# A decoder's retention rows: queries transposed in blocks on VectorE and placed by 16 transfers, the next x loaded from ScalarE's queue

## The chip, the cores and the metric

One core of a Trainium2 chip runs the whole program. The metric is the device time of one execution in microseconds; the median over runs is compared.

## The reference

Eight sequences of 512 tokens with 512 features go through three residual blocks, each followed by a layer norm without weights:

```
x = layernorm(x + retention(x))            # 8 heads of 64; rotary on half of each head
x = layernorm(x + memory_attention(x))     # 64 memory tokens a sequence, with a mask
x = layernorm(x + ffn(x))                  # 512 -> 2048 -> 512, 4-bit weights plus rank-16 terms
```

Retention takes q, k and v from x by one weight, turns the first 32 features of each head of q and k by position-dependent angles and scales, and forms `(q kT * decay) v` under a causal mask. Each head's result is normalised over all tokens and features of its head, scaled by a weight and a bias, multiplied by `mish(x wgT)` and projected by `wo`. The feed-forward weights are `(code - 7.5) * scale`, one scale for each 64 input features, and a low-rank product is added.

## The kernel before

Five engines run five instruction streams; semaphores alone order them. A matrix product in high precision is three fp32r products, high by high, low by high and high by low; each operand stands as a rounded upper half (ScalarE's copy) and a lower half (a subtraction on VectorE or GpSimd).

Two phases follow one another. The retention phase works row by row (a row is a sequence), and overlaps row b with the projections of row b + 1. `part(b, ret, proj, more)` is called for b = -1 (projections of the first row alone), for 0 to 5 in full (a loop from 1), for 6 (`more` is false: no further x is to be loaded) and for 7 (`last_row`, which also starts the first row's memory attention). In this text the first turn is the passage from b = -1 to b = 0, the second row's timeline is that of b = 1, and the seventh row is b = 6.

In a full part TensorE goes through four pairs of heads: scores of the pair, one chunk of the next row's q/k projection (`project_qk`), the statistics product of the last pair, and the pair's retention product. It then follows the list `THEN_BOTH`, where G is a gate projection, V a value projection, ST a statistics product, L a low-rank product of the weight stock, and T a group of four 128x128 transposes (`transpose_qk`, L898 to L910; even T are queries, odd T keys, of one pair of heads each). At last come four output chunks (`project_out`), with three chunk states (`chunk_state`) between them, and the scores of the next row's first pair. G, V, ST and L alternate between two PSUM banks `pas`, and ScalarE frees them by its copies in the same order (`stage`, L1174 to L1202). Transposed q and k go to PSUM `psc` and are copied by ScalarE to `q_T` and `k_T` (L1179). After the list ScalarE rounds the next x to `x_h` (L1230), and VectorE forms `x_l` (L1244) between the residuals (L1357) and the running state sums (L1346, L1348); the subtraction for quarter c stands in VectorE's order behind residual c.

`x_raw` holds the x that is next to be split. SP loads it at the start of a part, when both halves of the last one are formed, which is some 50 us before ScalarE reads it. SP's further work in a part: it stores the normalised row (`x_tok` to `x1s`), waits for that store, loads `x_tok` with the next row, and then does four turns of the weight stock, `turn(i)`: low-rank piece, codes, scales and the store of an earlier piece to DRAM (`stock.store`). The stock's ScalarE side (`turn`, L1205 on) copies a product, rounds the low-rank piece, and writes the upper half of an earlier piece, for which it waits until the store before has landed. For b = 6 SP loads the first row's x1 into `x_raw` instead of an x.

In the feed-forward phase the memory attention's input is transposed in 32x32 blocks on VectorE (`blocks`, L368), and 16 transfers place the blocks (`place`, L239 to L243): block column j of partition group g goes to partition group j, 128 bytes a piece. The phase's first part (b = -1) computes two up products and one down product of the first row, needs the last row's norm (`row_stats`, `layer_norm`, at the end of VectorE's `last_row`), and a low-rank product of the `Tail`, the last four weight pieces.

```
sp.wait_ge(xs_hi, NK * (b + 1))      # L789, SP: both halves of the last x are formed
sp.dma_start(x_raw, xT[b + 2])       # L797, shortened
act.wait_ge(x_in, 16 * (b + 2))      # L1227, ScalarE
activation(x_h[:, k, :], x_raw[:, k, :], Copy)   # L1230, shortened, for each quarter k
```

Of the kernel before, what the change touches and what calls it, by code (L numbers as in the profile page):

```python
# [29 lines left out]
P = 128  # L30
# [12 lines left out]
Q = 32  # L43
# [9 lines left out]
THEN_BOTH = [("G", 0), ("V", 0), ("ST", 3), ("T", 0), ("T", 1), ("G", 1), ("T", 2), ("V", 1), ("L", 0), ("T", 3),  # L53
             ("G", 2), ("T", 4), ("V", 2), ("L", 1), ("T", 5), ("G", 3), ("T", 6), ("V", 3), ("L", 2), ("T", 7)]
# [90 lines left out]
class Shared:  # L145
# [4 lines left out]
    def __init__(self, nc, stack):  # L150
# [10 lines left out]
        self.x_h, self.x_l = sb("x_h", [P, NK, S], F32R), sb("x_l", [P, NK, S], F32R)  # L161
# [500 lines left out]
def retention_phase(nc, sh, xT, x, ctxT, ctx_in, mask, wqkT, wvgT, woT, gnw, gnb, tab, consts, x1s, qs, ss, ls, wsc):  # L662
    with ExitStack() as stack:
# [47 lines left out]
        init = sem("init")  # L711
        qk_done, v_done, g_done, t_done, s_done = map(sem, ("qk_done", "v_done", "g_done", "t_done", "s_done"))
# [22 lines left out]
        def rotated(b, c):  # L735

            if isinstance(b, int) and b == 0 and c % 2:
                return [y_t[:, n, :].rearrange("p (a h d) -> p a h d", a=2, h=NH) for n in range(2)]
            return rot_a[:, :, :, :], rot_b[:, :, :, :]

        def sync(sp):
# [21 lines left out]
            def part(b, ret, proj, more):  # L763
# [11 lines left out]
                def context_ahead():  # L775
                    sp.wait_ge(t_done, 2 * NP * B)
                    sp.wait_ge(s_done, (NC - 1) * B)
                    memory.load_context(sp, 0, ctxT, ctx_in, mask)
# [10 lines left out]
                if more:  # L789

                    if ret:
                        sp.wait_ge(xs_hi, NK * (b + 1))
                        sp.wait_ge(xs_lo, NK * (b + 1))
                    else:
                        sp.wait_ge(first_hi, NK)
                        sp.wait_ge(first_xlo, NK)
                    sp.dma_start(x_raw[:, :, :], xT[b + 2].rearrange("(k p) t -> p k t", p=P)).then_inc(x_in, 16)  # L797
                if proj and not more:
                    sp.wait_ge(xs_hi, NK * (b + 1))
                    sp.wait_ge(xs_lo, NK * (b + 1))  # L800
                    memory.load_x1(sp, 0, x1s)
                if not proj:
                    stock.store(sp, NB - 1)
                if ret and not (isinstance(b, int) and b == 0):
                    sp.wait_ge(x1_done, b)
                    sp.dma_start(x1s[b - 1].rearrange("(c p) n -> p c n", p=P), x_tok[:, :, :]).then_inc(x1_out, 16)
                    sp.wait_ge(x1_out, 16 * b)
                if ret:
                    sp.dma_start(x_tok[:, :, :], x[b].rearrange("(c p) n -> p c n", p=P)).then_inc(xtok_in, 16)
# [3 lines left out]
                elif proj:  # L813
                    for i in range(NP):
# [12 lines left out]
        def tensor(pe):  # L827
# [5 lines left out]
            def project_qk_first():  # L833
# [4 lines left out]

                for k in range(NK - 1):
# [57 lines left out]
            def transpose_qk(b, t):  # L897

                if t == 0:
# [4 lines left out]
                if t >= 2:  # L904
                    pe.wait_ge(t_read, 2 * NP * b + t - 1)
                p = t // 2
                for c in range(NC):
                    src = qk_tok[:, c, t % 2, 2 * p:2 * p + 2, :].rearrange("p h d -> p (h d)")
                    last = nc.tensor.transpose(psc[t % 2][:, c, :], src, ident)
# [16 lines left out]
            def scores(b, p):  # L926

                if p == 0:
                    pe.wait_ge(t_read, 2 * NP * (b + 1))
# [178 lines left out]
        def scalar(act):  # L1108
# [30 lines left out]
            def last_row(b, order):  # L1139
# [10 lines left out]
                memory.exponentials(act, 0)  # L1150
                stats(1)
# [6 lines left out]
                stock.hi(act, NB - 1, NP - 1)  # L1158
                stats(3)
# [11 lines left out]
            def part(b, ret, proj, more):  # L1171
                order = pass_order(ret, proj)

                def stage(what, i):  # L1174
                    r = b + 1
                    if what == "T":
                        dst = (q_T, k_T)[i % 2]
                        act.wait_ge(t_done, 2 * NP * r + i + 1)
                        nc.scalar.activation(dst[:, i // 2, :], psc[i % 2][:, :, :], ACT.Copy).then_inc(t_read, 1)  # L1179
# [41 lines left out]
                for what, i in then_order(ret, proj):  # L1221
                    stage(what, i)
                    if ret and (what, i) == ("G", 1):
                        norm_pair(b, NP - 1)
                if more:

                    act.wait_ge(x_in, 16 * (b + 2))  # L1227
                    act.wait_ge(g_done, NP * (b + 2))
                    for k in range(NK):
                        nc.scalar.activation(x_h[:, k, :], x_raw[:, k, :], ACT.Copy).then_inc(xs_hi, 1)  # L1230
# [805 lines left out]
```

## Time and profile before

| | |
|---|---|
| median of 3 runs | 1389.31 us (1389.21 to 1389.38) |
| the profiled execution | 1390.93 us, span 1389.1 us, mean granted clock 0.997 |
| TensorE, VectorE, ScalarE, GpSimd busy | 98%, 61%, 34%, 21% |
| chain that ended last | TensorE 92%, DMA 3%, ScalarE 2%, VectorE 2% |
| query and key transposes on TensorE | 256, mean 273 ns |
| DMA, share of 16 engines | 28.9%, mean 86 GB/s |

All times are microseconds from the span's start. A row of a timeline gives the start, the time, the engine, the line of the kernel, the operation, the tiles (written from read) and how many instructions are merged; in brackets stands how long the engine was idle before, and who released it. Matmuls overlap in the pipeline, so the time between two starts is what a product costs, not its own duration. The retention phase reaches to about 632 us, the feed-forward phase from there to the end.

### The profile page before, as it was taken

How to read it: one execution, taken by the hardware profiler on the slowest of the kernel's cores; microseconds unless marked ns; L12 is line 12 of the kernel's file. 1: busy time of each engine (PE TensorE's matmuls, PEld its weight loads, DVE VectorE, ACT ScalarE, POOL GpSimd, SP SyncE). 2: the span in 40 equal slices, each digit the busy share in tenths (PEclk: the TensorE clock that was granted, in tenths of full speed). 3: DMA queues.
4: the chain of work that ended last, by engine and by line, in shares of the span. 5: the costliest groups of instructions: out<-in, count | busy, mean ns of one | idle time of the engine just before them, and what ended most of it. 6: DMA issues, size and time to landing. Idle time of an engine off the chain costs nothing.

```text
span 1389.1 us, 19929 instructions
## 1 busy us (share of the span) xinstructions
PE 1365.9 (98%) x7004; PEld 1121.3 (81%) x7004; DVE 849.8 (61%) x1564; ACT 475.4 (34%) x823; POOL 286.7 (21%) x272
## 2 busy tenths in 40 slices
PE   8999999999999999997999999999999999999998
PEld 6888888888888888876888888888888888888886
DVE  5879787878788787884455344453553544535413
ACT  4415161625344252534322322323223223232221
POOL 3233444443435244423310000000000000000000
PEclk9999999999999999999999999999999999999999
DMA  8012333241413333288403113023031130230100
GB/s 262 27 49 94 127 106 130 72 134 66 143 60 126 104 108 128 80 313 288 121 17 87 31 31 102 0 59 74 17 85 30 30 100 3 47 86 15 46 0 31
DMA packets 177379, 119.03 MB, mean 86 GB/s; under 512 B 128320, under 2 KB 128448, under 8 KB 177344
## 3 DMA queue, kind: packets, MB, share of 16 engines
q1 hardware_dynamic: 177344, 118.57, 28.9%
q8 instruction: 21, 0.34, 0.1%
q14 instruction: 14, 0.11, 0.0%
HBM read 72.40 MB, written 31.46 MB: 75 GB/s over the span
## 4 chain that ended last, share of the span: by engine, by line
PE 92%; DMA 3%; ACT 2%; DVE 2%; issue 1%; SPq 1%; POOL 0%; POOLq 0%; DVEq 0%; ACTq 0%
PE pup L1699 8%; PE pup L1701 8%; PE pdn L1699 8%; PE pdn L1701 8%; PE pdn L1700 8%; PE pup L1700 8%; PE pas L829 4%; PE acc L829 4%; PE pas L831 4%; PE pas L830 4%; PE acc L830 4%; PE acc L831 4%; PE psc L936 2%; PE pret L958 2%; PE pret L829 2%; PE pret L831 2%
## 5 line engine op out<-in xcount | busy, mean ns | idle before, releaser
L1852 DVE TENSOR_TENSOR hid_l<-hid,hid_h 128x512 fp32r<-128x512 f32 x120 | 85.4, 711 | 320.8 <-ACT hid_h L1801 320.6
L1800 ACT ACTIVATE hid<-pup,bup_s 128x512 f32<-128x512 f32 x128 | 88.2, 689 | 490.8 <-PE pup L1701 490.8
L1699 PE MATMUL pup<-x_h,w_h 128*128 128x512 f32 x512 | 203.3, 397 | 1.8 <-DVE x_l L354 1.8
L1701 PE MATMUL pup<-x_l,w_h 128*128 128x512 f32 x512 | 201.5, 393 | 0.0
L1700 PE MATMUL pup<-x_h,w_l 128*128 128x512 f32 x512 | 199.8, 390 | 0.0
L1699 PE MATMUL pdn<-wd,hid_h 128*128 128x512 f32 x480 | 189.2, 394 | 5.3 <-DVE hid_l L1852 5.3
L1701 PE MATMUL pdn<-wd,hid_h 128*128 128x512 f32 x480 | 189.1, 394 | 0.0
L1700 PE MATMUL pdn<-wd,hid_l 128*128 128x512 f32 x480 | 188.8, 393 | 0.0
L1699 PEld LDWEIGHTS pup<-x_h,w_h 128*128 128x128 f32 x512 | 96.2, 188 | 22.4 <-DVE x_tok L1357 2.2
L1701 PEld LDWEIGHTS pup<-x_l,w_h 128*128 128x128 f32 x512 | 96.2, 188 | 22.3
L1700 PEld LDWEIGHTS pup<-x_h,w_l 128*128 128x128 f32 x512 | 96.5, 188 | 21.1
L1334 DVE RECIPROCAL sc_T<-sc_T 128x512 f32<-128x512 f32 x32 | 107.1, 3345 | 9.8 <-ACT sc_T L1202 9.7
L1699 PEld LDWEIGHTS pdn<-wd,hid_h 128*128 128x128 f32 x480 | 90.7, 189 | 25.9 <-DVE hid_l L1852 5.7
L1700 PEld LDWEIGHTS pdn<-wd,hid_l 128*128 128x128 f32 x480 | 90.6, 189 | 20.7
L1701 PEld LDWEIGHTS pdn<-wd,hid_h 128*128 128x128 f32 x480 | 90.5, 189 | 20.6
L829 PE MATMUL acc<-w_h,x_h 128*128 128x512 f32 x224 | 90.7, 405 | 0.5 <-DVE state L1348 0.5
L830 PE MATMUL acc<-w_h,x_l 128*128 128x512 f32 x224 | 87.7, 392 | 0.0
L831 PE MATMUL acc<-w_l,x_h 128*128 128x512 f32 x224 | 87.3, 390 | 0.0
L1979 POOL TENSOR_TENSOR m_rs<-m_ve,half 128x4 f32<-128x4 f32 x7 | 7.1, 1009 | 384.8 <-DVE m_ve L451 384.8
L1801 ACT ACTIVATE hid_h<-pup,bup_s 128x512 fp32r<-128x512 f32 x120 | 81.8, 682 | 0.0
L554 POOL TENSOR_TENSOR pc_l_st<-pc_l_raw,pc_l_st 16x128 fp32r<-16x128 f32 (+1 forms) x56 | 49.4, 883 | 103.7 <-ACT pc_l_st L547 100.6
L1128 ACT ACTIVATE y_t<-pret,ab_b,ab 128x512 f32<-128x512 f32 x32 | 24.8, 775 | 92.3 <-DVE ab_b L1307 92.3
(258 smaller groups left out, 2619.3 us busy)
## 6 DMA issues: line engine op xcount, KB each, us to landing
w_scratch<-pc_hl SPq DMA_DIRECT2D x28, 512.0 KB, 3.6
x_l<-x_blocks SPq DMA_DIRECT2D x224, 64.0 KB, 2.1
x_tok<-in_x SPq DMA_DIRECT2D x8, 1024.0 KB, 5.2
x_scratch<-x_tok SPq DMA_DIRECT2D x8, 1024.0 KB, 10.5
x_raw<-x_scratch SPq DMA_DIRECT2D x8, 1024.0 KB, 5.6
out<-z_out SPq DMA_DIRECT2D x30, 256.0 KB, 2.0
pc_w<-in_ss SPq DMA_DIRECT2D x56, 128.0 KB, 3.0
pc_q<-in_qs SPq DMA_DIRECT2D x28, 256.0 KB, 2.8
```

What stands on the lines that cost most here:

```text
L554: self.nc.gpsimd.tensor_tensor(self.l_st[rows, cols], self.l_raw[rows, cols], self.l_st[rows, cols].bitcast(F32), ALU.subtract).then_inc(s ...
L829: nc.tensor.matmul(dst, lh, rh, start=first, stop=False)
L830: nc.tensor.matmul(dst, ll, rh, start=False, stop=False)
L831: return nc.tensor.matmul(dst, lh, rl, start=False, stop=last)
L936: mm = nc.tensor.matmul(psc[e][:, c, :], k_T[rows, p, ts], q_T[rows, p, ts], start=True, stop=True)
L1334: link(nc.vector.reciprocal(tmp, tmp))
L1699: nc.tensor.matmul(dst, lh, rh, start=first, stop=False)
L1700: nc.tensor.matmul(dst, ll, rh, start=False, stop=False)
L1701: return nc.tensor.matmul(dst, lh, rl, start=False, stop=last)
L1800: nc.scalar.activation(hid[:, f % 2, :], pup[f % 2][:, :], ACT.Relu, bias=bup_s[:, f:f + 1])
L1801: nc.scalar.activation(hid_slot(f, held == 2)[0], pup[f % 2][:, :], ACT.Relu, bias=bup_s[:, f:f + 1]).then_inc(hid_done, 1)
L1852: return nc.vector.tensor_tensor(dst, a, hi.bitcast(F32), ALU.subtract)
```

## The change

- Rows 1 to 7: the four T of the queries are gone from `THEN_BOTH`. `block_q` transposes each chunk's rotated queries in 32x32 blocks on VectorE into `x_raw`, behind the masks of a pair; SP's `place_q` places them in `q_T` by 16 transfers, eight ahead of the first `turn` and eight behind it, when all four chunks are there and the last reader of the old `q_T` is done. The first row keeps its transposes. T of the keys alternate between the two `psc` banks by pair; `t_base` and `t_count` count them.
- The next x goes to `x_next`, which has the address of `x_l`. ScalarE issues its load behind the last V copy and when the gate projections are done, so that no reader of the old `x_l` is left. The lower half is formed in place.
- For b = 6 ScalarE loads x1 behind T5, when the last placement has landed. For the last row ScalarE stores row 6 and loads row 7's `x_tok`.
- At the start TensorE runs two products of zeros as soon as VectorE's memset is done, and VectorE forms the lower half of the third weight piece behind the first rotations.
- At the passage to the feed-forward phase VectorE forms `hid_l` of the first hidden tile ahead of the last row's statistics, ScalarE splits the tail's first low-rank piece behind the first relu, and SP loads that piece ahead of the first down weights.

```
@@ 50
-THEN_BOTH = [("G", 0), ("V", 0), ("ST", 3), ("T", 0), ("T", 1), ("G", 1), ("T", 2), ("V", 1), ("L", 0), ("T", 3),
-             ("G", 2), ("T", 4), ("V", 2), ("L", 1), ("T", 5), ("G", 3), ("T", 6), ("V", 3), ("L", 2), ("T", 7)]
+THEN_BOTH = [("G", 0), ("V", 0), ("ST", 3), ("T", 1), ("G", 1), ("V", 1), ("L", 0), ("T", 3), ("G", 2), ("V", 2),
+             ("L", 1), ("T", 5), ("G", 3), ("V", 3), ("L", 2), ("T", 7)]
@@ 158
-        self.x_h, self.x_l = sb("x_h", [P, NK, S], F32R), sb("x_l", [P, NK, S], F32R)
+        self.x_h = sb("x_h", [P, NK, S], F32R)
+        with nc.sbuf_tensor("x_next", [P, NK, S], F32) as self.x_next:
+            pass
+        self.x_l = sb("x_l", [P, NK, S], F32R)
@@ 709
+        qb_done, qt_in = sem("qb_done"), sem("qt_in")
@@ 737
+        def store_row(eng, r):
+            eng.wait_ge(x1_done, r + 1)
+            eng.dma_start(x1s[r].rearrange("(c p) n -> p c n", p=P), x_tok[:, :, :]).then_inc(x1_out, 16)
...
+        def load_tokens(eng, r):
+            if not (isinstance(r, int) and r == 0):
+                eng.wait_ge(x1_out, 16 * r)
+            eng.dma_start(x_tok[:, :, :], x[r].rearrange("(c p) n -> p c n", p=P)).then_inc(xtok_in, 16)
...
+        def t_base(r):
...
+            return 0 if isinstance(r, int) and r == 0 else NP * (r + 1)
...
+        def t_count(r, t):
...
+            return t if isinstance(r, int) and r == 0 else t_base(r) + t // 2
@@ 773
-                    sp.wait_ge(t_done, 2 * NP * B)
+                    sp.wait_ge(t_done, t_base(B))
@@ 786
-                if more:
...
-                    if ret:
-                        sp.wait_ge(xs_hi, NK * (b + 1))
-                        sp.wait_ge(xs_lo, NK * (b + 1))
-                    else:
-                        sp.wait_ge(first_hi, NK)
-                        sp.wait_ge(first_xlo, NK)
-                    sp.dma_start(x_raw[:, :, :], xT[b + 2].rearrange("(k p) t -> p k t", p=P)).then_inc(x_in, 16)
-                if proj and not more:
-                    sp.wait_ge(xs_hi, NK * (b + 1))
-                    sp.wait_ge(xs_lo, NK * (b + 1))
-                    memory.load_x1(sp, 0, x1s)
+                def place_q(groups):
...
+                    sp.wait_ge(qb_done, NC * (b + 1))
+                    sp.wait_ge(r_done, NP * (b + 1))
+                    for g in groups:
+                        for j in range(P // Q):
+                            dst = q_T[j * Q:(j + 1) * Q, :, :].rearrange("p k (c g t) -> p (k c) g t", c=NC, g=P // Q)
+                            blk = x_raw[g * Q:(g + 1) * Q, j, :].rearrange("p (n t) -> p n t", t=Q)
+                            sp.dma_start(dst[:, :, g, :], blk).then_inc(qt_in, 16)
...
-                if ret and not (isinstance(b, int) and b == 0):
-                    sp.wait_ge(x1_done, b)
-                    sp.dma_start(x1s[b - 1].rearrange("(c p) n -> p c n", p=P), x_tok[:, :, :]).then_inc(x1_out, 16)
-                    sp.wait_ge(x1_out, 16 * b)
-                if ret:
-                    sp.dma_start(x_tok[:, :, :], x[b].rearrange("(c p) n -> p c n", p=P)).then_inc(xtok_in, 16)
+                if ret and proj and not (isinstance(b, int) and b == 0):
+                    store_row(sp, b - 1)
+                if ret and proj:
+                    load_tokens(sp, b)
...
-                    for i in range(NP):
+                    place_q((0, 1))
+                    turn(0)
+                    place_q((2, 3))
+                    for i in range(1, NP):
@@ 836
+                pe.wait_ge(dve_link, 1)
+                idle = state[:, 0, :, :].rearrange("p q n -> p (q n)")
+                for _ in range(2):
+                    nc.tensor.matmul(qk_first[0][:, 0, :], state[:, 0, 0, :], idle, start=True, stop=True)
@@ 896
-                if t == 0:
+                if t < 2 and (t == 0 or not (isinstance(b, int) and b == 0)):
...
-                if t >= 2:
-                    pe.wait_ge(t_read, 2 * NP * b + t - 1)
+                half = isinstance(b, int) and b == 0
+                slot = t % 2 if half else t // 2 % 2
+                if t >= (2 if half else 4):
+                    pe.wait_ge(t_read, t_count(b, t) - 1)
...
-                    last = nc.tensor.transpose(psc[t % 2][:, c, :], src, ident)
+                    last = nc.tensor.transpose(psc[slot][:, c, :], src, ident)
@@ 926
-                    pe.wait_ge(t_read, 2 * NP * (b + 1))
+                    pe.wait_ge(t_read, t_base(b + 1))
+                    if not (isinstance(b, int) and b == 0):
+                        pe.wait_ge(qt_in, 16 * 16 * b)
@@ 1148
+                store_row(act, b - 1)
@@ 1156
+                load_tokens(act, b)
@@ 1175
-                        act.wait_ge(t_done, 2 * NP * r + i + 1)
-                        nc.scalar.activation(dst[:, i // 2, :], psc[i % 2][:, :, :], ACT.Copy).then_inc(t_read, 1)
+                        act.wait_ge(t_done, t_count(r, i) + 1)
+                        slot = i // 2 % 2 if ret else i % 2
+                        nc.scalar.activation(dst[:, i // 2, :], psc[slot][:, :, :], ACT.Copy).then_inc(t_read, 1)
@@ 1222
+                    if (what, i) == ("V", NC - 1) and more:
+                        act.wait_ge(g_done, NP * (b + 2))
+                        act.dma_start(sh.x_next[:, :, :],
+                                      xT[b + 2].rearrange("(k p) t -> p k t", p=P)).then_inc(x_in, 16)
+                    if (what, i) == ("T", 5) and not more:
+                        act.wait_ge(qt_in, 16 * 16 * (b + 1))
+                        act.wait_ge(x1_out, 16 * b)
+                        memory.load_x1(act, 0, x1s)
...
-                    act.wait_ge(g_done, NP * (b + 2))
...
-                        nc.scalar.activation(x_h[:, k, :], x_raw[:, k, :], ACT.Copy).then_inc(xs_hi, 1)
+                        nc.scalar.activation(x_h[:, k, :], sh.x_next[:, k, :], ACT.Copy).then_inc(xs_hi, 1)
@@ 1285
+            def block_q(b, c):
...
+                dve.wait_ge(rot_done, NC * b + c + 1)
+                if c == 0:
+                    wait(dve, qt_in, 16 * 16 * (b - 1))
+                src = qk_tok[:, c, 0, :, :].rearrange("p h d -> p (h d)").rearrange("p (k j t) -> p k j t", k=NK, j=P // Q)
+                dst = x_raw[:, :, :].rearrange("p j (k c t) -> p k j c t", k=NK, c=NC)
+                nc.vector.transpose(dst[:, :, :, c, :], src).then_inc(qb_done, 1)
@@ 1359
-                sub(x_l[:, k, :], x_raw[:, k, :], x_h[:, k, :]).then_inc(xs_lo, 1)
+                sub(x_l[:, k, :], sh.x_next[:, k, :], x_h[:, k, :]).then_inc(xs_lo, 1)
@@ 1423
-                row_stats(b, 0)
...
-                row_stats(b, 1)
...
-                row_stats(b, 2)
-                layer_norm(b, link)
@@ 1439
-                    assert link.n == LINKS_RET + LINKS_NORM - 2 * (NP - 1)
...
+                    def row_end():
+                        for c in range(NC - 1):
+                            row_stats(b, c)
+                        layer_norm(b, link)
+                        assert link.n == LINKS_RET + LINKS_NORM - 2 * (NP - 1)
+                    sh.row_end = row_end
...
-                    for n in range(3):
+                    for n in range(2):
...
+                    weight_lo(2)
...
+                        block_q(b + 1, p - 1)
@@ 1460
+                    block_q(b + 1, NC - 1)
@@ 1678
+                    tail.load_lora(sp, 0)
...
-                    tail.load_lora(sp, 0)
@@ 1833
-                if not ffn:
-                    act.wait_ge(sh.o_done, NC * B)
-                    tail.split_lora(act, 0)
@@ 1844
+                            act.wait_ge(sh.o_done, NC * B)
+                            tail.split_lora(act, 0)
@@ 1933
+                if not ffn:
+                    sh.row_end()
```

## Rows read from the trace of the kernel before

**Rows 1.** Page: busy us, share of span, instructions of each engine.
```profile
PE 1365.9 (98%) x7004; PEld 1121.3 (81%) x7004; DVE 849.8 (61%) x1564; ACT 475.4 (34%) x823; POOL 286.7 (21%) x272
```

**Rows 2.** TensorE's waits, whole span: for whom, us, times, longest.
```profile
PE pdn L1699 <- DVE hid_l L1852: 5.3, 1, 5.3
PE pup L1699 <- DVE x_l L354: 1.8, 1, 1.8
```

**Rows 3.** Timeline of TensorE, second row: start, us, engine, line, operation, tiles, count.
```profile
176.37 1.07 PE L909 MATMUL psc<-cst,qk_tok 128*128 128x128 f32 x8
...
194.02 0.60 PE L909 MATMUL psc<-cst,qk_tok 128*128 128x128 f32 x4
...
194.38 0.48 PE L829 MATMUL pas<-w_h,x_h 128*128 128x512 f32 x1
...
208.97 0.47 PE L829 MATMUL pret<-wo_h,y_h 128*128 128x512 f32 x1
```

**Rows 4.** Timeline of VectorE and SP, feed-forward stage: blocks and their placement.
```profile
668.55 2.49 DVE L368 STREAM_TRANSPOSE x_blocks<-x_raw 128x512 f32<-128x512 f32 x4 [1.71 <-DMA x_raw<-x_scratch]
...
671.07 11.19 SPq L243 DMA_DIRECT2D x_l<-x_blocks  x16
```

**Rows 5.** DMA issues: tiles, queue, count, KB each, median us to landing.
```profile
x_l<-x_blocks SPq DMA_DIRECT2D x224, 64.0 KB, 2.1
...
x_tok<-in_x SPq DMA_DIRECT2D x8, 1024.0 KB, 5.2
...
x_scratch<-x_tok SPq DMA_DIRECT2D x8, 1024.0 KB, 10.5
...
x_raw<-in_xT SPq DMA_DIRECT2D x7, 1024.0 KB, 8.6
```

**Rows 6.** Timeline of ScalarE, second row; in brackets idle time and releaser.
```profile
194.25 0.63 ACT L584 ACTIVATE pc_hl<-pc_w 128x512 fp32r<-128x512 f32 x1 [2.03 <-DMA w_scratch<-pc_hl]
...
197.91 0.59 ACT L1188 ACTIVATE v_tok<-pas 128x512 f32<-128x512 f32 x1
```

**Rows 7.** Timeline of VectorE, second row.
```profile
204.09 0.90 DVE L1244 TENSOR_TENSOR x_l<-x_raw,x_h 128x512 fp32r<-128x512 f32 x1
...
205.61 0.69 DVE L1357 TENSOR_TENSOR x_tok<-pret,x_tok 128x512 f32<-128x512 f32 x1
```

**Rows 8.** Timeline of ScalarE, VectorE and TensorE, first turn.
```profile
55.91 0.60 ACT L1188 ACTIVATE v_tok<-pas 128x512 f32<-128x512 f32 x1 [2.05 <-PE pas L831]
...
59.38 1.82 DVE L1348 TENSOR_TENSOR state<-acc,state 64x256 f32<-64x256 f32 x4
...
61.44 0.47 PE L829 MATMUL acc<-w_h,x_h 128*128 128x512 f32 x1 [0.52 <-DVE state L1348]
```

**Rows 9.** Timeline of SP and TensorE, seventh row.
```profile
568.92 0.59 SPq L543 DMA_DIRECT2D w_scratch<-pc_hl  x1
...
576.19 0.39 PE L560 MATMUL pas<-pc_l_st 80*128 80x512 f32 x1
```

**Rows 10.** Timeline of VectorE, GpSimd and TensorE, passage to the feed-forward rows.
```profile
632.58 1.29 DVE L1357 TENSOR_TENSOR x_tok<-psc,x_tok 128x512 f32<-128x512 f32 x2 [4.64 <-DMA x_tok<-in_x]
...
640.36 0.16 DVE L1375 TENSOR_SCALAR ln_ve<-ln_mv 128x4 f32<-128x4 f32 x1
...
643.37 1.78 POOL L627 TENSOR_TENSOR tl_st<-tl_raw,tl_st 16x128 fp32r<-16x128 f32 x2 [1.48 <-ACT tl_st L620]
...
645.75 0.79 PE L1699 MATMUL pdn<-wd,hid_h 128*128 128x512 f32 x1 [5.31 <-DVE hid_l L1852]
...
650.51 0.39 PE L633 MATMUL acc<-tl_st 80*128 80x512 f32 x1
```

**Rows 11.** Timeline of VectorE and TensorE, start of the program.
```profile
1.17 1.34 DVE L1247 MEMSET state<- 128x1536 f32 x1 [0.29 <-issue]
...
6.34 1.22 PE L836 MATMUL pas<-w_h,x_h 128*128 128x512 f32 x2 [6.34 <-ACT w_h L1113]
...
11.61 0.62 PE L836 MATMUL pret<-w_h,x_l 128*128 128x512 f32 x2
```

## The prediction

> **What bounds the kernel now.** I read the page's busy times first, then TensorE's waits, then the timelines of one middle row, of the first turn, the seventh row and the passage to the feed-forward rows. TensorE is busy 98% of the span, VectorE 61%, ScalarE 34% [rows 1], so a microsecond of TensorE's work in the retention rows is worth about a microsecond. What TensorE waits for is short: beside the first load, 5.3 us for `hid_l` and 1.8 us for `x_l` at the passage [rows 2]. The reader is to see there that both gaps lie in one place, and that no loop stage has one.
>
> **Query transposes taken off TensorE.** In rows 1 to 7 (seven of eight; the first row keeps its own) sixteen 128x128 transposes go. T0 shares a group with T1: eight take 1.07 us, four 0.60 us, so 0.47 us go. T2, T4 and T6 stand alone like the T at 194.02: 0.36 us to the next start, and the product behind takes 0.48 us where its neighbours take 0.40 us, 0.08 us of switch: 3 x 0.44 us [rows 3]. That is 1.79 us a row, 12.5 us in all. Four ScalarE copies of about 0.6 us go with them.
>
> **What replaces them.** VectorE gets four block transposes a row, 2.49 us for four, and SP 16 transfers, 11.19 us of issue for 16, i.e. 0.70 us each, landing 2.1 us after [rows 4, 5]. Each block transpose comes behind a pair of masks, where VectorE waits for ScalarE's statistics: hidden, I take 0. With that cover gone it is at most 7 x 2.49 = 17.4 us; a gain has no cause. SP has nothing else to issue until the first `turn`'s split is done, some 10 us after the last rotation, and 8 x 0.70 = 5.6 us fit there; the other eight stand ahead of the second `turn` and push its loads and its store back by 1 to 2 us. Queries are then down some 12 us before the first scores need them.
>
> **What keeps a middle row from giving all 1.79 us.** ScalarE runs behind TensorE there: its copy of the stock's upper half waits 2.03 us for a store until 194.25, and the third V copy starts at 197.91 [rows 6]. That store's chain moves only with the first `turn`, about 0.8 us earlier. TensorE's banks are freed by ScalarE, so I take 0.2 us of wait and a gain of 1.6 us.
>
> Next comes x. It used to be loaded some 50 us ahead; now its place is the lower half's, so it is issued behind the last V copy, at 197.91 less 0.8 = 197.1 in this row's clock. Alone, such a megabyte lands in 5.2 us, beside a store of a row in a median of 8.6, and a row's store in 10.5 [rows 5]. Here the codes, scales and a half-megabyte store are beside it: I take 7.5, so 204.6. ScalarE converts the first quarter (0.6, as its V copy of the same shape [rows 6]); VectorE's subtraction and row statistic take 205.61 - 204.09 = 1.5, the residual of chunk 1 0.7 [rows 7]: ready at 204.6 + 2.8 = 207.4. In the kernel before, the same subtraction began at 204.09 and that residual at 205.61 [rows 7]; the fourth output chunk on TensorE, which waits for it, began at 208.97 [rows 3] and moves to 208.97 - 1.6 = 207.37. So it just fits: 0 us at 7.5, 1.1 us a row at 8.6, 3.0 at 10.5. Behind ScalarE's wait for x are queued the conversions, the stock's last read and the row's norm, none of them sooner needed than that residual. No transfer of ScalarE's stands in this trace; its issue costs it what SP's do, 0.4 to 0.7 us, which is inside the next number. I take 0.2: a net of 1.4 us over the six rows with a next x, **-8.4 us** (ends: -10.7 and +8).
>
> The Trainium skill's "DMA: Bandwidth & Descriptors" (Issuing engines are not separate DMA queues) says that transfers of ScalarE and SP run on the same 16 engines and interleave, so the other queue brings no bandwidth of its own. By that the landing is nearer 8.6 than 5.2, the row's net nearer 0.5 us, and the sum -4.2 (third rival).
>
> **The first turn.** No x was waited for there. Now it is issued behind the V copy at 55.91 + 0.6, less the 2.1 us that the start gains: 54.4; landing 5.2 us (nothing is beside it) 59.6; first quarter converted 60.2, subtracted 60.8. Behind that subtraction stand the two other state sums, 1.82 us for four halves: 62.5 with the semaphores. The first projection waits for all three sums; it began at 61.44 after a 0.52 us wait, so would be ready at 58.8 [rows 8]. A new gap of about 3.9 us, against 0.5: **+3.4 us** (ends: 2 and 7 us, by landings of 4 and 8.6).
>
> **The start.** Two idle products begin when the memset at 1.17 + 1.34 = 2.5 us is done. Before, the first products ran 0.43 us apart from 6.34 to 11.61, and 0.23 apart after [rows 11]: a clock of 1.2, then 2.4 GHz. Twelve slow ones cost 12 x 0.2 = 2.4 us. I take that the rise comes nearly as much earlier as the work: **-2.1 us** (ends: 0 and -2.7); the third weight half, which now follows the rotations, is needed some 10 us later.
>
> **The seventh row** has no next x; instead ScalarE loads the first x1 after T5, and first waits until all 16 transfers have landed. The first `turn` ends with the store at 568.92 [rows 9]; 0.8 earlier, 568.1 + 0.5; eight issues of 0.70 us and 2.1 us of landing: 576.3. Behind this wait on ScalarE stand tanh and copy of the last gate (0.6 each, as in [rows 6]), V3, the third stock product, T7 and the x1 conversions. TensorE's third stock product needs the gate's bank: about 577.9. It began at 576.19 [rows 9] and would begin at 574.5. A gap of 3.4 us; x1 itself, some 5.2 us of landing later, is down about when TensorE comes to it. Instead of -1.7 us the row gives **+2.0 us** (ends: -1.8, +4).
>
> **The passage to the feed-forward rows.** ScalarE now stores row 6 and loads the last x about ten microseconds earlier, out of SP's line. The residual that waited 4.64 us for x until 632.58 can run from 627.94 on, and the 1.8 us gap ahead of the first up product goes [rows 2, 10]. The relu is no longer behind the wait for the low-rank piece: TensorE reaches `down` at 645.75 - 5.31 - 1.8 = 638.6, after 24 up products of 0.24 us from 632.9 on; the first twelve, two relus and a subtraction of 0.6 to 0.7 us each put `hid_l` at 637.6, so the 5.3 us gap goes too. Next late is the first tail product, at 650.51 before. It needs the low-rank split on GpSimd (1.78 us), behind the root of the last row's norm, which ended at 643.37 - 1.48 = 641.9, 1.4 us after the norm's last statistic at 640.5. Those statistics now start behind `hid_l` and take three times 0.6 and 1.4: 637.6 + 3.2 = 640.8, as late as before. Root and split end at 640.8 + 1.4 + 1.8 = 644.0, and TensorE arrives at 638.6 + 2.8 = 641.4 [rows 10]. So a gap of 2.6 us remains, and the product moves from 650.51 to 644.0: **-6.5 us** (ends: -7.1; and -2, where ScalarE's wait for row 6's store, amid the weight loads, holds up the last row).
>
> **Clock.** After the 5.31 us gap the 12 products from 645.75 to 650.51 took 4.76 us where 12 x 0.23 = 2.76 would do [rows 10]: 2.0 us. Three new gaps of 3.9, 3.4 and 2.6 us may each cost this; I count one: **+2.0 us** (ends 0 and 3 x 2.6, the half of 6.34 to 11.61).
>
> The Trainium skill's "TensorE: Matmul & The Clock Gate" (Part 1) puts it that idling throttles and activity releases the throttle. The trace agrees where the gap was 5.31 us; at 1.8 us there was no fall, and between the two nothing here decides; by the rule each new gap is a candidate (first rival).
>
> **The sum.** -8.4 + 3.4 - 2.1 + 2.0 - 6.5 + 2.0 = -9.6 us. The profiled execution took 1390.93 us, 1389.1 of span and 1.8 around it: 1381.3. The runs' median, 1389.31, is 1.6 us less, so I forecast **1379.7 us**. About 0.2% (2.8 us) is what a measurement of this kernel can tell from no change: faster is below 1386.5, slower above 1392.1.
>
> **Rivals.**
> - *All gaps lower the clock.* For it: the start and the 5.31 us gap; against it: these are shorter. Two more gaps at 2.0 to 2.6 us: 1384 to 1385.5. Chance 0.15.
> - *The gaps don't open*: transfers are placed sooner, or x lands in 4 us. Then the first turn and the seventh row give 2.4 + 3.4 us back and the clock 2: 1372. For it: SP's 16 issues at 0.70 us are mostly overlapped; against: ScalarE's strict order. Chance 0.13.
> - *ScalarE and the store chain set the row*, so TensorE's 1.79 us is mostly waited away (0.5 us a row left): 1379.7 + 6 x 0.9 = 1385, to 1388 with two clock falls. An x that lands at 8.6 us everywhere costs the same. For it: the 2.03 us wait at 194.25; against: that wait moves up with the first turn. Chance 0.14.
> - *Slower: the next x lands late.* In every middle row TensorE's fourth output chunk then waits for the residual behind the subtraction of x. Each microsecond past 7.7 (7.5 and the 0.2 counted) costs 6 us in all; from 7.7 + 9.6/6 = 9.3 us of landing on nothing is gained, and at 10.5, the median of a row's store, it is 1379.7 + 6 x 2.8 = 1396. For it: 13 transfers of SP in the same stretch; against: 8.6 us was beside a whole megabyte. Chance 0.08.
>
> The forecast's case (1376 to 1383.5) keeps 0.50, of which I leave 0.03 to what none of these shows. Faster: 0.47 + 0.13 of the first rival + 0.13 + 0.07, half of the third: 0.80; slower: 0.08; within 0.2% the rest, 0.12. The range 1372 to 1388 leaves out the late x, the tail of the third case and half of the gapless one.
>
> **What would show it.** The changed profile should have transposes x144 instead of x256 on TensorE; VectorE's busy time up by some 17 us and ScalarE's down by as much; waits of TensorE for a state sum at the first turn of about 4 us, for the gate's copy in the seventh row of about 3 us, and for the low-rank split of about 3 us; none for `hid_l`. In a middle row x should land 7 to 8 us after its issue, and the fourth output chunk wait little. It is wrong if TensorE waits over 1 us in every middle row, if the last row itself gets a gap, or if the clock falls in a stretch that isn't one of these three.

## The result: slower by 1.4%

The changed kernel takes 1409.15 us (median of 1404.41 to 1410.86) against 1389.26 us of the kernel before on the same chip: a ratio of 1.0138, 95% interval 1.0124 to 1.0151. The forecast was 1379.7 us and faster. The profiled execution took 1410.86 us with a span of 1409.0 us; it is the slowest of the four, at a mean granted clock of 0.987, where the fastest has 0.994. Line numbers below are those of each changed kernel; L848, for instance, is the split product that was L829.

The page's busy times of the changed kernel, which answer to [rows 1]:

```profile
PE 1371.8 (97%) x6896; PEld 1119.5 (79%) x6896; DVE 857.0 (61%) x1592; ACT 463.3 (33%) x795; POOL 289.4 (21%) x272
```

TensorE executes 108 instructions less (144 transposes instead of 256) and is yet busy 5.9 us longer: its products became slower, not more. Its waits, against the two of [rows 2] (waited for by whom, us, times, longest):

```profile
PE pret L848 <- DVE x_tok L1403: 13.8, 6, 2.9
PE pas L563 <- ACT gate L1228: 3.8, 3, 3.5
PE pdn L1750 <- issue: 3.7, 1, 3.7
PE acc L848 <- DVE state L1394: 3.5, 1, 3.5
```

The first line is new and comes once in every row from 0 to 5: the fourth output chunk waits for the residual of chunk 1. The others are the seventh row, the passage and the first turn. Behind nearly all of them the clock falls. Windows of TensorE (stretch; its length, busy time and count, granted clock, DMA share, GB/s) behind a wait in row 1, just after that, at the first turn and at the passage:

```profile
212.70:216.20 3.50, 3.43 (x8) 0.52 0.57 206
216.20:225.00 8.80, 8.80 (x57) 1.00 0.00 0
62.20:65.70 3.50, 3.46 (x9) 0.54 0.21 56
663.40:670.30 6.90, 5.81 (x14) 0.52 1.05 348
```

The reader is to see half clock (1.2 instead of 2.4 GHz) for about 3.4 us or twice that, eight times in the run: at the first turn, at the ends of rows 1 to 5, in the seventh row and at the passage. In all 34.1 us lie at half clock, and TensorE works in 31.7 of them, so about 16 us are lost. The kernel before had 6.8 us of it, 4.1 of them worked, behind its one long wait. Start and end of the span are left out of these sums.

Where the 19.9 us between the spans arise is read from the first score products of each row on TensorE, as row lengths in us:

```
                          row 0   rows 1-5 (mean)   row 6
before                     76.3        75.8          74.6
changed                    81.3        79.0          78.2
x load left out            79.5        74.6          79.3
upper half behind x_h      80.0        75.5          78.3
placing first              81.5        75.9          74.9
idle products in the wait  83.0        77.2          78.2
row 1's x early            76.1        79.1          79.5
all findings               74.7        75.1          73.7
and turn(1)'s hi           74.7        74.2          73.6
```

The start gives -2.2 us, row 0 +4.9, rows 1 to 5 together +16.1, row 6 +3.7, and all that follows the first score of row 7 -2.6.

A middle row in the timelines of the changed kernel (SP's queue, ScalarE with the x load on its queue, VectorE, TensorE), against [rows 3, 6, 7]:

```profile
199.07 0.38 SPq L542 DMA_DIRECT2D pc_l_raw<-in_ls  x1
...
201.68 0.55 SPq L546 DMA_DIRECT2D w_scratch<-pc_hl  x1
...
199.11 0.45 ACTq L1257 DMA_DIRECT2D x_next<-in_xT  x1
...
202.13 0.74 ACT L550 ACTIVATE pc_l_st<-pc_l_raw 80x640 fp32r<-80x640 f32 x1 [1.57 <-DMA pc_l_raw<-in_ls]
208.82 0.64 ACT L587 ACTIVATE pc_hl<-pc_w 128x512 fp32r<-128x512 f32 x1 [5.95 <-DMA w_scratch<-pc_hl]
209.35 0.58 ACT L1209 ACTIVATE k_T<-psc 128x512 f32<-128x512 f32 x1
209.83 2.18 ACT L1267 ACTIVATE x_h<-x_next 128x512 fp32r<-128x512 f32 x4
...
206.86 0.69 DVE L575 SCALAR_TENSOR_TENSOR pc_w<-pc_q,pc_w 128x512 f32<-128x512 int32 x1 [2.56 <-DMA pc_q<-in_qs]
...
212.03 0.69 DVE L1403 TENSOR_TENSOR x_tok<-pret,x_tok 128x512 f32<-128x512 f32 x1
...
212.77 0.80 PE L848 MATMUL pret<-wo_h,y_h 128*128 128x512 f32 x1 [2.16 <-DVE x_tok L1403]
213.37 0.63 PE L849 MATMUL pret<-wo_h,y_l 128*128 128x512 f32 x1
```

Read it from below. The output chunk waits 2.16 us for the residual at 212.03, which stands on VectorE behind the subtraction of x, which needs `x_h`. ScalarE converts x only at 209.83. Not because x is late: issued at 199.11, with its median landing of 7.0 us (below) it is down at about 206. In ScalarE's order the stock's `hi`, the copy of its upper half (L587), comes first, and it waits 5.95 us for a store that SP issued at 201.68, 7.1 us earlier. The DMA issues, against [rows 5] (tiles, queue, count, KB each, median us to landing):

```profile
w_scratch<-pc_hl SPq DMA_DIRECT2D x28, 512.0 KB, 3.6
...
x_next<-in_xT ACTq DMA_DIRECT2D x7, 1024.0 KB, 7.0
...
q_T<-x_raw SPq DMA_DIRECT2D x112, 64.0 KB, 2.3
```

So a store that has a median of 3.6 us needs 7.1 us here, with x's megabyte in flight on the other queue. In the kernel before, `hi` stands at the same place ahead of the conversions, and its store is down after 3.8 us (second row, SP's queue and ScalarE):

```profile
198.02 0.45 SPq L543 DMA_DIRECT2D w_scratch<-pc_hl  x1
...
201.86 0.63 ACT L584 ACTIVATE pc_hl<-pc_w 128x512 fp32r<-128x512 f32 x1 [2.26 <-DMA w_scratch<-pc_hl]
```

First turn, seventh row and passage, against [rows 8 to 10] (ScalarE, VectorE, TensorE, SP):

```profile
53.69 0.44 ACTq L1257 DMA_DIRECT2D x_next<-in_xT  x1
...
60.17 1.82 DVE L1394 TENSOR_TENSOR state<-acc,state 64x256 f32<-64x256 f32 x4
...
62.23 0.57 PE L848 MATMUL acc<-w_h,x_h 128*128 128x512 f32 x1 [3.54 <-DVE state L1394]
...
595.87 0.60 ACT L1227 ACTIVATE sc_T<-pas 128x512 f32<-128x512 f32 x1 [3.57 <-DMA q_T<-x_raw]
...
597.01 0.50 PE L563 MATMUL pas<-pc_l_st 80*128 80x512 f32 x1 [3.48 <-ACT gate L1228]
...
653.71 0.99 SPq L1708 DMA_DIRECT2D wd<-w_scratch  x2
...
664.49 0.76 PE L1750 MATMUL pdn<-wd,hid_h 128*128 128x512 f32 x1 [3.73 <-issue]
```

The first two are the waits that were forecast. The third wasn't: the first `down` waits for the first block of the down weights, called wd0 below. Its two transfers are issued from 653.71 on, and the later one lands 10.2 us after its issue, at 664.4.

### The profile page after: what moved, and what is told of

It is laid out like the page before. It is cut to its first block, busy times and chain, and to the rows that moved or that the text cites. A ratio compares the mean times of both kernels' runs of the same rounds, so it can differ in the third digit from the quotient of the medians.

```text
span 1409.0 us, 19842 instructions
## 1 busy us (share of the span) xinstructions
PE 1371.8 (97%) x6896; PEld 1119.5 (79%) x6896; DVE 857.0 (61%) x1592; ACT 463.3 (33%) x795; POOL 289.4 (21%) x272
## 4 chain that ended last, share of the span: by engine, by line
PE 82%; SPq 4%; DMA 4%; issue 4%; DVE 3%; ACT 2%; POOL 1%; POOLq 0%; ACTq 0%; DVEq 0%
PE pup L1750 8%; PE pup L1752 8%; PE pdn L1750 8%; PE pup L1751 8%; PE pdn L1752 8%; PE pdn L1751 8%; PE acc L848 4%; PE acc L849 4%; PE acc L850 4%; DMA w_scratch<-pc_hl 3%; PE psc L963 2%; SPq L818 2%; PE pret L985 2%; PE pas L848 2%; PE pas L850 2%
## 5 line engine op out<-in xcount | busy, mean ns | idle before, releaser
L1752 PEld LDWEIGHTS pdn<-wd,hid_h 128*128 128x128 f32 x480 | 90.7, 189 | 20.6
L848 PE MATMUL acc<-w_h,x_h 128*128 128x512 f32 x224 | 91.2, 407 | 3.5 <-DVE state L1394 3.5
L557 POOL TENSOR_TENSOR pc_l_st<-pc_l_raw,pc_l_st 16x128 fp32r<-16x128 f32 (+1 forms) x56 | 52.6, 939 | 118.3 <-ACT pc_l_st L550 115.3
L848 PE MATMUL pret<-wo_h,y_h 128*128 128x512 f32 x116 | 52.6, 453 | 13.8 <-DVE x_tok L1403 13.8
```

The costliest lines, as they stand in the source:

```text
L557: self.nc.gpsimd.tensor_tensor(self.l_st[rows, cols], self.l_raw[rows, cols], self.l_st[rows, cols].bitcast(F32), ALU.subtract).then_inc(s ...
L848: nc.tensor.matmul(dst, lh, rh, start=first, stop=False)
L1752: return nc.tensor.matmul(dst, lh, rl, start=False, stop=last)
```

## Experiments

The main theory: the conversion of x stands in ScalarE's order behind `hi`, whose store lands late beside x. Rival A: x itself lands too late. Rival B: VectorE's own added work sets the residual. Rival C: the clock falls for another reason than the waits. Rival D: SP, or the placing, makes the store late. Each time is a median; ratios are to the kernel before, run beside it. The edits are shortened to the lines that carry the change.

**The x load left out**

```diff
-if (what, i) == ("V", NC - 1) and more:          # load next x
+if (what, i) == ("V", NC - 1) and more and not ret:
-    nc.scalar.activation(x_h[:, k, :], sh.x_next[:, k, :], ACT.Copy)
+    nc.scalar.activation(x_h[:, k, :], wo_h[:, k, :].bitcast(F32), ACT.Copy)
```

> Changed kernel without the megabyte of next x in rows 0 to 5: the load is left out there, and x_h and x_l of the next row are made from the resident output weights instead, by the same eight instructions in the same places (the rows' values are not the reference's). SP's order and ScalarE's order stay. Theory, sharpened by the first runs (x's load slows every transfer issued around it: the store of turn(1), the low-rank load, the quantised load, 5 to 8 us instead of 2 to 4): the store lands in about 3.6 us again, hi and x_h come 3 us sooner, no wait at project_out(3), no fall of the clock: a middle row of about 74.7 us (before 75.8, changed 78.3), 1384 to 1389 us in all. Rival D (SP's late issue of turn(1) behind place_q, or the placing transfers themselves, make it late): the wait stays at 1.5 us or more and the time above 1398.

Measured: 1388.21 us, ratio 0.9988 (0.9979 to 0.9998). In row 1 (SP's queue, ScalarE):

```profile
200.07 0.45 SPq L546 DMA_DIRECT2D w_scratch<-pc_hl  x1
...
204.21 0.63 ACT L587 ACTIVATE pc_hl<-pc_w 128x512 fp32r<-128x512 f32 x1 [2.79 <-DMA w_scratch<-pc_hl]
```

This row began 1.85 us earlier than in the changed kernel, so SP issues the store where it did (201.9 in the changed row's clock) and has it down in 4.1 us instead of 7.1. No middle row waits at its end, and rows 1 to 5 take 74.6 us. That ends rival D: order and issue times are the same, only x's megabyte is gone. Row 0 keeps its wait at the first turn and row 6 its own, as they should.

**`hi` of turn(2) behind the conversions of x**

```diff
 # ScalarE, turn(i), rows 0 to 5
-    stock.hi(act, n - 1, (i - 1) % NP)
+    if i != 2: stock.hi(act, n - 1, (i - 1) % NP)
 for k in range(NK):
     nc.scalar.activation(x_h[:, k, :], sh.x_next[:, k, :], ACT.Copy)
+own_hi(2)                       # the line taken out above
```

> Changed kernel with SP's order kept; ScalarE's stock hi of turn(2) (middle rows) moved behind T7 and the four x_h conversions. Theory: x_h starts when x lands (about 206 in row 1, was 209.8), x_l about 207, residual 1 about 209, so project_out(3) waits 0 to 0.3 us: 6 rows by 3.5 to 3.9 us, 1386 to 1390 us, unless the later hi holds the stock's next store up. Rival A (x lands late): 1407 to 1411. Rival B (VectorE): 1405 to 1409.

Measured: 1390.38 us, ratio 1.0006 (0.9996 to 1.0015), 0.4 us above the range. Row 1 (ScalarE, VectorE, TensorE):

```profile
206.14 2.19 ACT L1272 ACTIVATE x_h<-x_next 128x512 fp32r<-128x512 f32 x4 [1.25 <-DMA x_next<-in_xT]
208.54 0.63 ACT L587 ACTIVATE pc_hl<-pc_w 128x512 fp32r<-128x512 f32 x1 [0.20 <-DMA w_scratch<-pc_hl]
...
206.56 0.69 DVE L575 SCALAR_TENSOR_TENSOR pc_w<-pc_q,pc_w 128x512 f32<-128x512 int32 x1 [3.27 <-DMA pc_q<-in_qs]
...
210.11 0.50 PE L848 MATMUL pret<-wo_h,y_h 128*128 128x512 f32 x1 [0.49 <-DVE x_tok L1410]
```

With x still loaded and still beside the store, one move in ScalarE's order takes 19 us off. Rival A falls as the cause, though ScalarE now waits 1.25 us for x itself. Of rival B a small part stays: VectorE is now held by the scaling L575, for codes that were issued 7.7 us before, beside x. Rows 1 to 5 take 75.5 us instead of the 74.6 without x; how much of that is due to either wasn't separated.

**Products of no use in the wait**

```diff
+if proj and more and c == 3:
+    idle_products(psc[0].rearrange("p c q -> p (c q)"), 8)
 project_out(b, c)
```

> Changed kernel with 8 products of no use (wo_h by wo_h into the free scores bank, about 0.22 us each) put between the state sums and project_out(3) in rows 0 to 5, so that TensorE works through most of the wait. Theory: the wait's end is set by VectorE and doesn't move, but TensorE's clock doesn't fall behind it: 6 rows by 1.7 us less, 1398 to 1402 us. Rival C (the clock falls for another reason than the wait): 1409 to 1411, half clock behind every row's end as before.

Measured: 1402.3 us, ratio 1.0096 (1.0073 to 1.0119), 6.9 us less than the changed kernel. First the line of TensorE's waits, then the window around the end of row 1 (columns as above):

```profile
PE pret L848 <- DVE x_tok L1405: 2.1, 5, 0.9
```
```profile
205.00:220.00 15.00, 14.06 (x80) 1.00 0.60 193
```

The residual comes no sooner, eight products are added, and the kernel is faster, because the clock stays up at the end of each of the rows 0 to 5. Rival C falls. The time is 0.3 us above the range.

**Placing all 16 first**

```diff
-place_q((0, 1))
-turn(0)
-place_q((2, 3))
+place_q((0, 1, 2, 3))
+turn(0)
```

> Changed kernel, but all 16 placing transfers issued before SP's first turn of the row, none behind it. Theory (ScalarE's order): next x is converted behind the stock's hi, which waits for a store that SP issues late and that lands in 7 us beside x. With the placing ahead, SP issues turn(1)'s store about 4 to 5 us sooner (about 25 us instead of 28.3 us after the row's retention ends), before x's load, it lands in about 3.6 us, x_h starts when x lands, and the 2.2 us wait of project_out(3) and the 3.4 us of half clock behind it go: 6 rows by 3.9 us, and some 4 us in the seventh row, whose x1 load waits for the placing: 1382 to 1388 us. Rival A (x itself lands too late for residual 1): unchanged, 1407 to 1411. Rival B (VectorE's own added work, scale(3) and its wait for pc_q, sets residual 1): 1403 to 1409.

Measured: 1391.46 us, ratio 1.0022 (1.0007 to 1.0036). The total is 3.5 us over the range, and the reason given was wrong. Row 1 (SP's queue, ScalarE, TensorE):

```profile
200.28 0.45 SPq L546 DMA_DIRECT2D w_scratch<-pc_hl  x1
...
207.86 0.63 ACT L587 ACTIVATE pc_hl<-pc_w 128x512 fp32r<-128x512 f32 x1 [6.37 <-DMA w_scratch<-pc_hl]
...
211.84 0.50 PE L847 MATMUL pret<-wo_h,y_h 128*128 128x512 f32 x1 [0.91 <-DVE x_tok L1402]
```

The store goes only 1.4 us sooner, not 4 to 5, since the loads ahead of it in SP's order wait for the stock's own chain (SP's waits ahead of the scales, L537 for GpSimd's L591, grow from 20.6 to 29.7 us in the whole run); it still meets x and takes 7.6 us. But 1.4 us is enough: the row's wait shrinks from 2.16 to 0.91 us, and at that the clock doesn't fall. The seventh row, whose x1 load waits for the placing, comes down from 78.2 to 74.9 us, as expected.

**Row 1's x at the start**

```diff
 # SP, ahead of the first rows
+sp.wait_ge(first_hi, NK); sp.wait_ge(first_xlo, NK)
+sp.dma_start(x_raw[:, :, :], xT[1].rearrange("(k p) t -> p k t", p=P)).then_inc(x_in, 16)
```

> Changed kernel, but row 1's x is loaded by SP into x_raw at the start, as in the kernel before, and converted from there; rows 2 to 7 as changed. The first turn's wait (3.5 us) and the 3.4 us of half clock behind it (1.7 us) go: row 0 of about 76 us instead of 81.3, 5 us less: 1402 to 1406 us. If the wait only moves on to what stands behind it (state 1, the accumulator), half of it or less goes: 1406 to 1409.

Measured: 1403.33 us, ratio 1.0097 (1.008 to 1.0114). Row 0 falls from 81.3 to 76.1 us; the wait at the first turn is 0.52 us again. Of these 5.1 us, 3.0 are that wait (3.54 before), 0.6 the wait at the row's end (1.64 to 1.09 us), and the rest, some 1.6 us, is the half clock that is gone.

**Start and passage alone, and what stands behind the passage's wait**

The first kernel is the one before with only the edits of start and passage. The second adds the first part of this, the third the second part, on GpSimd:

```diff
-sp.wait_ge(sh.stored, 16 * NB)
+sp.wait_ge(sh.stored, 16 * (NB - 1))
+load_wd(sp, 0)
+sp.wait_ge(sh.stored, 16 * NB)
 ...
-load_wd(sp, 0)
```
```diff
-pool.wait_ge(sh.lnrs_done, B)       # row 7's inverse deviations came before
 tail.split_lora_lo(pool, 0)
+sh.last_root()                      # and come now
+pool.wait_ge(sh.lnrs_done, B)
```

> The kernel before with only the start's and the passage's edits (zero products, the weight's low half behind the rotations, row 6's store and row 7's tokens on ScalarE's queue, row 7's statistics and the low-rank split behind the FFN's first products, the low-rank load ahead of wd0). Start -2.2 us, as in the changed kernel's trace. Passage: if its 3.7 us wait for wd0 (whose loads stand behind SP's wait for the stock's last store) is the passage's own, 1383 to 1385 us; if the wait comes from the rows' edits, the passage gives the 6.5 us forecast: 1380 to 1382.

> The kernel of e4 (start and passage alone) with wd0's two loads issued ahead of SP's wait for the stock's last store, which they don't need. Theory: the wait of the first down product (2.8 us there) is wd0's landing; it goes, with what half clock stands behind it (up to 1.7 us for each 3.4 us): 1380 to 1382.5 us. If the transfers of the passage (weights, row store, x) share out the same bandwidth so that wd0 lands no sooner: 1384 to 1386.

> The kernel of e5 (start, passage, wd0 first) with GpSimd's low half of the tail's first low-rank factors ahead of row 7's inverse deviations instead of behind them. In e5 the first tail product waited 2.9 us for that split, which stood in GpSimd's order behind row 7's statistics, and these stand since the change behind the FFN's first low halves. Theory: split done by about 638 us instead of 642.7, the wait goes and no half clock stands behind it: 1385.0 to 1380.5 to 1383. If the wait only passes on to the next in line (the row's normalisation, the next weights): 1384 to 1386.

Measured: 1384.89 us, ratio 0.9973 (0.9963 to 0.9982); 1384.96 us, 0.9965 (0.9951 to 0.9979); 1383.96 us, 0.9961 (0.9949 to 0.9973). TensorE's wait at the passage in the three kernels:

```profile
PE pdn L1715 <- issue: 2.8, 1, 2.8
```
```profile
PE acc L633 <- POOL tl_st L627: 2.9, 1, 2.9
```
```profile
PE pdn L1719 <- DVE hid_l L1871: 3.3, 1, 3.3
```

The first time is that of a wait of the passage's own, which doesn't come from the rows' edits. The other two lie 2.5 and 1.0 us above their ranges: each time the wait that was named went, and the time stayed. Whichever is served first, some 3 us are left for the next in line. ScalarE of the third kernel shows what the last one is:

```profile
640.80 2.93 ACT L186 ACTIVATE x_tok<-x_tok,ln_nb,ln_rs 128x512 f32<-128x512 f32 x4 [3.61 <-POOL ln_nb L1570]
643.64 0.66 ACT L1820 ACTIVATE hid<-pup,bup_s 128x512 f32<-128x512 f32 x1
```

The second relu stands behind the 2.93 us of row 7's normalisation, which itself waits 3.61 us for statistics that now come after the first `hid_l`. That order is the same in all three kernels, and VectorE begins the second `hid_l` at 645.02, 644.98 and 644.91 us: neither edit moves it. That ScalarE's order there is the whole of what remains wasn't tried.

**A version of all findings**

Placing first; x into `x_raw` from SP's own queue right behind turn(0)'s store; `hi` of turn(2) behind `x_h`; row 1's x at the start; wd0 first. The last step below moves turn(1)'s `hi` as well.

```diff
 turn(0)
+sp.wait_ge(qt_in, 16 * 16 * (b + 1))
+sp.dma_start(x_raw[:, :, :], xT[b + 2].rearrange("(k p) t -> p k t", p=P)).then_inc(x_in, 16)
```

> A version of all findings: 16 placings ahead of turn(0); next x into x_raw from SP's own queue behind turn(0)'s transfers, about 6 us sooner than now and behind its store in the same queue; ScalarE's hi of turn(2) behind x_h; row 1's x at the start; wd0 ahead of the wait for the last store. Start -2.2 us, seven rows by 0.8 to 1.1 us, passage -4.5 to -6.5 us: 1373 to 1378 us. If x's megabyte now holds up the low-rank load of turn(1) and with it ScalarE's order, so that TensorE waits for a bank (pas) in the middle of the row: rows of 76 us and over, 1382 to 1390.

> The version of all findings (f1) with the same move on GpSimd: 1378.6 less 2 to 4.5 us: 1374 to 1377 us; if the wait passes on: 1378 to 1379.

Measured: 1378.63 us, ratio 0.9922 (0.9906 to 0.9939), 0.6 us above the range, and with the split moved 1379.48 us, 0.9933 (0.9917 to 0.995), 2.5 us above: the wait passes on here too. The first kernel's waits in the rows:

```profile
PE pas L563 <- ACT gate L1233: 3.7, 6, 0.9
```

The third low-rank product waits for a bank that ScalarE frees behind `hi` of turn(1) and its wait for a store. So that `hi` was moved as well, behind the last V copy:

```diff
+if ret and more and (what, i) == ("V", 3):
+    own_hi(1)
```

> The version of all findings (f1) with turn(1)'s hi in rows 0 to 5 moved behind the third V copy as well. In f1 the third low-rank product waits 0.3 to 0.9 us a row for the gate's copy, which stands in ScalarE's order behind that hi and its 3 us wait for a store. Theory (ScalarE's strict order sets what is left): the wait goes, six rows of about 74.6 us instead of 75.1, 1375 to 1377 us. If the later hi pushes the next store and the low-rank split of turn(2) back by as much, so that the x_h conversions or the low-rank product of turn(3) are late: 1378 to 1382.

Measured: 1374.3 us, ratio 0.9889 (0.9871 to 0.9907), 0.7 us below the range. The wait in the rows is gone but for 0.3 us; the passage keeps its own:

```profile
PE acc L636 <- POOL tl_st L630: 3.2, 1, 3.2
...
PE pas L563 <- ACT gate L1233: 0.3, 1, 0.3
```

Rows 1 to 5 take 74.2 us each, 1.6 us less than before. This version beats the kernel before by 1.1% and the changed one by 35 us.

## Why the prediction was wrong, step by step

- **Query transposes, 1.79 us a row, 1.6 taken:** right in size. In the best version a middle row is 1.6 us shorter. In rows 1 to 5 of the changed kernel TensorE is ready for the fourth output chunk 71.8 to 72.1 us after the row's first score, instead of 72.9: 0.8 to 1.1 us are there, and more than spent by the wait.
- **What replaces them, 0:** right for VectorE: with x left out no middle row waits at its end, and the block transposes stay. Its busy time rose by 7.2 us and not 17: the 28 block transposes took 19.7 us, but the products with the gate 0.79 us each instead of 1.04, for a reason that stays open. SP's shift of "1 to 2 us" was seen too, but not what it costs: with all 16 placed first the store goes 1.4 us sooner and the row's wait falls from 2.16 to 0.91 us, though the store meets x all the same.
- **What keeps a middle row from giving all, -8.4 us: the step that failed.** The landing of x was right (7.5 taken, 7.0 measured), and the place of the wait was named, as the rival "the next x lands late" (1396 us). The text listed what is queued *behind* ScalarE's wait for x, and not what stands *ahead* of it: `hi`, with a wait for a store. And it priced what SP's transfers do to x, not what x does to SP's transfers: 3.6 to 7.1 us for the store, and 7.2 for codes with a median of 2.9. Instead of "it just fits" came 2 to 2.9 us of wait in rows 1 to 5 and 1.6 in row 0, so the sign of being wrong that the prediction set itself, over 1 us in every middle row; for -8.4 us in six rows, rows 1 to 5 gave +16.1. The Trainium skill's "DMA: Bandwidth & Descriptors" (Issuing engines are not separate DMA queues) states that transfers interleave on the same DMA engines whichever engine issued them. It was drawn on only for x's own landing; the trace agrees with it on the store as well, 3.6 to 7.1 us.
- **Clock, one fall, +2.0 us: mis-sized.** There were eight falls. Behind a row-end wait TensorE goes from the fourth chunk to the next scores in 4.5 us instead of 2.9, so one fall costs 1.6 us (2.5 in row 4, where it lasts twice as long), not far from the 2.0 taken. But the row-end waits, forecast at 0.2 us, bring five of them, and all three forecast gaps brought theirs. The rival "all gaps lower the clock" was right on the three, at a chance of 0.15. The Trainium skill's "TensorE: Matmul & The Clock Gate" (Part 1) states that idling throttles. The run with the idle products agrees: filled, the same wait costs no clock, 1402.3 us instead of 1409.15.
- **First turn, +3.4 us:** right as a wait (3.54 us for a forecast 3.9); with the clock behind it 4.6 us.
- **Start, -2.1 us:** -2.2 us; the first score of row 0 comes at 57.53 us instead of 59.77.
- **Seventh row, +2.0 us:** the wait is as forecast, 3.48 us for 3.4; the row gave +3.7 us, the difference being the clock (3.4 us at half, 1.7 lost).
- **Passage, -6.5 us: failed.** The gap ahead of the first up product went, and -2.6 us came. The forecast put the last wait on the low-rank split and left out wd0, for which the first `down` waits 3.73 us. With wd0 served sooner, in the kernel with start and passage alone, the forecast's own wait appears, 2.91 us for 2.6. But the time stays there too: the second `hid_l`, behind row 7's normalisation on ScalarE, isn't in the forecast, and neither of the two edits there moved it.

The sum by what the runs show: -2.2 of start, -11.2 of transposes (7 x 1.6), +13.8 of row-end waits, +3.0 and +3.5 of the two forecast ones, -3.4 of the passage's (3.7 for 5.3 + 1.8), +13.8 of clock (31.7 us worked at half clock less 4.1, halved) make 17.3 of the 19.9 us. The other 2.6 us were not assigned; rows 1 to 5 of the changed kernel, 0.5 to 0.8 us each short of the 1.6, are of that size.

## What to carry to other kernels

Where a load moves from early to just in time, list for its consumer everything that stands ahead of it on the in-order engine, each with the wait that it can meet, and price the load's own effect on the transfers in flight beside it. An instruction that waits for a transfer and is needed late belongs behind those needed soon: moving two of them gave 18.8 us and, in the version of all findings, 4.3, where the change took some 11 us of work off TensorE (7 rows by 1.6). Count each new wait of the busiest engine with the clock behind it, or fill it.

## What the hardware showed that was not expected

- The clock is sensitive to short waits. In the changed kernel row-end waits of 1.96, 2.16, 2.37, 2.85 and 2.81 us were each followed by half clock; one of 1.64 us was not, nor were any of 0.43 to 1.55 us with the placing first. It is no fixed answer, though: a wait of 3.2 us at the passage (with the split moved, in the version of all findings) was followed by full clock.
- A saving of 1.25 us in a row-end wait (row 1, 2.16 to 0.91) was worth 2.6 us of the row.
- One megabyte on ScalarE's queue about doubled or more what was issued on SP's around it: in row 1 of the changed kernel 512 KB of store took 7.1 us instead of a median of 3.6, and 256 KB of codes 7.2 instead of 2.9. It isn't the other queue that does it: in the version of all findings x goes out on SP's own queue, and the low-rank load issued 2.4 us behind it took 7.0 us, where the one ahead of it took 2.8.
